# Three attentions carried in two halves of their head groups, each half through all steps alone

## The chip, the cores and the metric

One Trainium2 chip, 8 cores, each with its own engines: TensorE (PE, with PEld for its weight loads), VectorE (DVE), ScalarE (ACT), GpSimd (POOL) and the SyncE queue (SP) for transfers. Every core does two of the 16 batches, with the same program and nothing exchanged. The metric is the device time of the slowest core, in microseconds (us); lower is better.

## The reference

`x` is (16, 128, 128): 16 batches of 128 tokens, 128 features. Four blocks follow one another, each an attention and a feed-forward part with a gated residual:

```python
x = x + tanh(g_xattn[0]) * L0_xattn(layernorm(x), ctx);  x = x + tanh(g_ffn[0]) * L0_ffn(layernorm(x))
x = x + tanh(g_xattn[1]) * L1_xattn(layernorm(x), ctx);  x = x + tanh(g_ffn[1]) * L1_ffn(layernorm(x))
x = x + tanh(g_xattn[2]) * L2_xattn(layernorm(x), ctx);  x = x + tanh(g_ffn[2]) * L2_ffn(layernorm(x))   # fp8 product
x = x + tanh(g_xattn[3]) * L3_xattn(layernorm(x), ctx);  x = x + tanh(g_ffn[3]) * L3_ffn(layernorm(x))

# each attention inside, 16 heads of width 8:
scores = einsum('bhqd,bhkd->bhqk', Q, K);  attn = softmax(scores);  out = einsum('bhqk,bhkd->bhqd', attn, V);  y = out @ Wo
```

L3_xattn holds two attentions: a causal one of x with itself, then one with the context, each with a layer norm and a ReLU, then a small dense layer. The change touches the last three attentions only: that of L2 (called attention 2 in the code), and the two of L3 (attention 3, causal, and attention 4).

## The kernel before

The program of a core is a row of stages; the last, `chain`, holds everything from attention 2 to the store and takes about the last 80 us. It is written out by hand: each engine has a list of calls in order (`run.tensor`, `run.scalar`, `run.vector`, `run.gpsimd`), and semaphores, one per kind of result and batch, join them. `a` is the attention (2, 3, 4), `b` the batch (0, 1) of the core. The two batches are interleaved in every list. `keep_warm(c, pe, n, bank)` (L376) puts n matmuls of zeros, 512 columns each, into TensorE's list where it would otherwise wait.

A head is 8 wide. The 16 heads lie as four groups g of four heads j; head j of a group has the 32 partitions 32j to 32j+31, a "strip": 8 rows of the value rounded, 8 of the rounding error, the running maximum and padding. One batch of one attention goes through these steps (lines of the profile in brackets):

1. `raw`, `queries` (L2082, L2086): transpose, copy to `LT` (ACT), project with the query weights. Attention 3 adds `keys` and `values` (L2090, L2094).
2. `highs` (ACT L2358), `lows` (DVE L2531): rounded part and error into the tile `T`, scaled by 1/std, which POOL computes (`root`, L1999) from the moments (DVE L2501 to L2505).
3. `strips` (PE L2067, four matmuls, one per group, full array) and a copy of all 512 columns to `Qs` (ACT L2377). `key_strips` in attention 3 in the same way.
4. `scores(a, b, n)` (PE L2116): for n = 0 the strips j = 0, 1, for n = 1 the strips j = 2, 3, all four groups: 8 matmuls on 32 rows of the array. The two strips of a call go to two PSUM banks, and n = 0 and n = 1 have different banks. In attention 3 two bf16 matmuls first write the causal mask into the banks (`seed`, L2074).
5. `maxima` (DVE L2544): one reduction over 1024 columns per n; results into `T`.
6. `maxima` on PE (L2067): the strips once more, now with the maxima of all 16 heads, four matmuls; copy to `Qn` (ACT L2385, or DVE L2552 in two places).
7. `weights(a, b, n)` (PE L2133): as scores, with queries and keys exchanged, so that scores minus maximum come out transposed. `exps` (ACT L2390): two of 512 columns for each n.
8. `sums(a, b, n)` (PE L2143): probabilities times values, 9 columns of output per head (8 and the sum), at the output partitions 32j, so only the array's column strips j are used; fp32, two instructions a head, 16 per call. n = 0 has j = 0, 1 and n = 1 has j = 2, 3. One copy of 512 columns to `OS` after both (ACT L2395).
9. `turn` (PE L2150, four transposes), `normalise` (DVE L2561, L2563), `turn_back` (PE L2155), copy (ACT L2399), `result` (PE L2159), `finish` (DVE L2570 or L2572).

Between attention 2 and 3 lies the fp8 product of L2_ffn: DVE rounds the activations with a run of ten small operations (`rounding`), then `rounded` and `product` on PE and ACT, and `product` on DVE. Attention 3's layer norm (`entry`) starts on X after that. After attention 4 comes a tail of small steps for two batches: `last_moments`, `normal`, `first`, `hidden`, `second`, `store`.

`HOME` (L1901) gives every step its PSUM bank by attention and batch; bank 0 is for keep_warm. The scores before, and the sums:

```python
for g in range(4):
    for k in range(2):
        rows = strip(2 * n + k)
        last = pe.matmul(banks[:, k, toks(g)], Qs[b][rows, g, :], Ks[rows, g, toks(b)], start=a != 3, stop=True, skip_group_check=a == 3)
...
for g in range(4):
    for j in (2 * n, 2 * n + 1):
        last = pe.matmul(bank("sums", a, b)[32 * j:32 * j + DK + 1, toks(g)], c.V[a - 1][:, b, 4 * g + j, :], PrT[b][j][:, g, :], ...)
```

## Time and profile before

| | |
|---|---|
| time, median of 3 runs | 217.19 us (216.55 to 234.81) |
| the profiled execution: time, span of its slowest core | 215.97 us, 214.2 us |
| spans of the 8 cores | 211.3 to 214.2 us |
| busy share of the span: PE, PEld, DVE, ACT, POOL | 89%, 67%, 57%, 42%, 26% |
| stage touched | about 130 us to the end |

Busy time of PE counts the matmuls of zeros too: 36.0 us of its 191.0 us over the whole program. The profile is of core 0, the slowest; the other cores were recorded in the same execution and can be asked for one by one. The granted clock is that of TensorE, 1.0 being 2.4 GHz and 0.5 being 1.2 GHz. "Chain" is the chain of waits that ended last. A row's time is from the start of its first instruction to the end of its last one.

### The profile page before, as it was taken

What the parts mean: (1) busy time and instruction counts of PE and PEld (TensorE: products, weight loads), DVE (VectorE), ACT (ScalarE), POOL (GpSimd) and SP (SyncE); (2) the same over time, 40 slices, a digit from 0 to 9 for tenths busy, and PEclk for the clock granted to TensorE, in tenths of its full rate; (3) what the DMA queues carried; (4) which work ended last, traced back from release to release, by engine and by line L of the source; (5) the groups of instructions that cost most, each with busy time, mean ns of one, the idle gap of its engine ahead of it and who ended that gap; (6) DMA issues with size and microseconds to landing.
All of it is one profiled execution on the core that took longest, in us unless ns stands there. A gap on an engine that the chain in (4) does not pass through costs nothing.

```text
span 214.2 us, 4318 instructions; the slowest of 8 cores (211.3 to 214.2 us)
## 1 busy us (share of the span) xinstructions
PE 191.0 (89%) x1637; PEld 143.4 (67%) x1652; DVE 123.1 (57%) x406; ACT 90.8 (42%) x244; POOL 55.3 (26%) x89
## 2 busy tenths in 40 slices
PE   0799979899999999999999999898799998888782
PEld 0577659699999756747978886665356664665342
DVE  1289992578855666365576424713967216824763
ACT  2049994472323433614244223264154563273321
POOL 2200549597895100021020002000242002101330
PEclk9999999999999999999999999658999999999999
DMA  6999999800000059950000000000000000000000
GB/s 119 293 284 326 325 324 342 302 2 3 2 2 3 0 196 392 275 171 0 0 2 3 2 3 0 3 0 0 0 3 0 3 0 0 3 0 3 2 0 25
DMA packets 3908, 18.27 MB, mean 85 GB/s; under 512 B 816, under 2 KB 1200, under 8 KB 3248
## 3 DMA queue, kind: packets, MB, share of 16 engines
q1 hardware_dynamic: 3744, 16.88, 24.7%
q0 software_dynamic: 144, 1.11, 1.6%
q8 instruction: 13, 0.21, 0.4%
q14 instruction: 7, 0.06, 0.1%
HBM read 17.86 MB, written 0.13 MB: 84 GB/s over the span
## 4 chain that ended last, share of the span: by engine, by line
PE 70%; DVE 13%; POOL 5%; issue 5%; ACT 4%; DMA 2%; POOLq 0%; ACTq 0%; DVEq 0%
PE P L376 9%; PE P L2143 6%; PE P L1045 5%; PE P L2067 3%; PE P L1030 3%; PE P L1032 3%; PE P L1031 3%; POOL experts_ew_low L348 3%; PE P L2133 2%; DVE chain_q_strips L2544 2%; PE P L666 2%; PE P L688 2%; PE P L1775 2%; PE P L676 2%; PE P L1797 2%
## 5 line engine op out<-in xcount | busy, mean ns | idle before, releaser
L376 PE MATMUL P<-zeros 128*128 128x512 bf16 x130 | 36.0, 384 | 0.8 <-issue 0.4
L1999 POOL TENSOR_TENSOR rstd<-chain_ve,minus_half 128x1 f32<-128x1 f32 x14 | 7.8, 559 | 60.3 <-DVE chain_ve L2505 60.2
L376 PEld LDWEIGHTS P<-zeros 128*128 128x128 bf16 x142 | 13.6, 103 | 8.5 <-issue 0.3
L2544 DVE TENSOR_REDUCE chain_q_strips<-P 128x8 fp32r<-128x1024 f32 x12 | 14.2, 1222 | 3.9 <-PE P L2116 3.9
L2390 ACT ACTIVATE chain_PrT<-P 128x512 f32<-128x512 f32 x24 | 12.7, 599 | 7.8 <-PE P L2133 7.7
L1086 ACT ACTIVATE experts_gelu<-P 128x256 f32<-128x256 f32 (+1 forms) x24 | 9.0, 382 | 14.9 <-PE P L1032 10.8
L348 POOL TENSOR_TENSOR experts_ew_low<-ew,experts_ew_high 128x704 fp32r<-128x704 f32 x8 | 14.0, 1754 | 0.6
L1030 PE MATMUL P<-experts_x_high,experts_ew_high 128*128 128x256 f32 (+1 forms) x48 | 14.1, 294 | 0.0
L2143 PE MATMUL P<-chain_PrT,V 128*9 128x128 f32 x192 | 13.6, 315 | 0.1
L1032 PE MATMUL P<-experts_x_low,experts_ew_high 128*128 128x256 f32 (+1 forms) x48 | 13.6, 283 | 0.0
L1031 PE MATMUL P<-experts_x_high,experts_ew_low 128*128 128x256 f32 (+1 forms) x48 | 13.6, 282 | 0.0
L1106 DVE TENSOR_TENSOR experts_hidden<-P,experts_gelu 128x256 f32<-128x256 f32 (+1 forms) x24 | 9.8, 421 | 6.4 <-ACT experts_gelu L1086 6.3
L787 ACT ACTIVATE attn_probs<-attn_probs,attn_minus_max 128x128 f32<-128x128 f32 x32 | 12.4, 401 | 0.0
L1045 PE MATMUL P<-ew,experts_hidden 128*128 128x128 f32 (+1 forms) x96 | 11.9, 275 | 0.1
L1045 PEld LDWEIGHTS P<-ew,experts_hidden 128*128 128x128 f32 (+1 forms) x96 | 11.3, 191 | 0.3 <-issue 0.3
L2143 PEld LDWEIGHTS P<-chain_PrT,V 128*9 128x9 f32 x192 | 9.0, 101 | 3.2 <-ACT chain_PrT L2390 0.5
L2561 DVE RECIPROCAL chain_rec<-P 128x16 f32<-128x16 f32 x6 | 1.5, 254 | 16.3 <-PE P L2150 16.3
L2067 PE MATMUL P<-pack_ones,chain_q_strips 128*128 128x128 f32 x48 | 8.7, 306 | 1.4 <-DVE chain_q_strips L2544 1.1
L1030 PEld LDWEIGHTS P<-experts_x_high,experts_ew_high 128*128 128x128 f32 (+1 forms) x48 | 8.7, 180 | 0.3 <-DVE experts_x_low L1096 0.3
L2067 PEld LDWEIGHTS P<-pack_ones,chain_q_strips 128*128 128x128 f32 x48 | 7.0, 206 | 2.9 <-DVE chain_q_strips L2531 0.9
L1031 PEld LDWEIGHTS P<-experts_x_high,experts_ew_low 128*128 128x128 f32 (+1 forms) x48 | 8.6, 180 | 0.0
L1032 PEld LDWEIGHTS P<-experts_x_low,experts_ew_high 128*128 128x128 f32 (+1 forms) x48 | 8.6, 179 | 0.0
(328 smaller groups left out, 443.2 us busy)
## 6 DMA issues: line engine op xcount, KB each, us to landing
ew<-in_ew SPq DMA_DIRECT2D x8, 544.0 KB, 23.4
ew<-in_ew SPq DMA_DIRECT2D x1, 4096.0 KB, 14.9
pack_router<-in_router SPq DMA_DIRECT2D x1, 1360.0 KB, 25.5
router_pack_expert_bias<-in_expert_bias SPq DMA_DIRECT2D x1, 1280.0 KB, 18.0
pack_ones<-in_ones POOLq DMA_DIRECT2D x1, 1088.0 KB, 13.2
pack_attention<-in_attention SPq DMA_DIRECT2D x1, 1024.0 KB, 18.6
pack_rows<-in_rows SPq DMA_DIRECT2D x1, 861.0 KB, 11.6
pack_last<-in_last SPq DMA_DIRECT2D x1, 576.0 KB, 26.5
```

The source lines that it names most:

```text
L348: g.tensor_tensor(c.ew_low[e % RING][:, :], w, high[:, :].bitcast(F32), ALU.subtract).then_inc(c.split_done, 1)
L376: pe.matmul(bank, c.warm[:, 0:128], c.warm[:, :], start=True, stop=True)
L787: last = s.activation(Pr[u % 3][:, n, :], Pr[u % 3][:, n, :], ACT.Exp, bias=nmx[u][:, n:n + 1], accum_out=tot[u][:, n:n + 1])
L1030: pe.matmul(dst, wh, xh[:, :], start=True, stop=False)
L1031: pe.matmul(dst, wl, xh[:, :], start=False, stop=False)
L1032: last = pe.matmul(dst, wh, xl[:, :], start=False, stop=True)
L1045: last = pe.matmul(down_bank(e)[:, toks(b)], Hd[e % 2][0:rows(f), f, toks(b)], w[0:rows(f), e, at:at + 128], start=(f == 0), stop=(f == LAST))
L1106: v.tensor_tensor(Hd[e % 2][0:rows(f), f, :], up_bank(n)[0:rows(f), NTOK:2 * NTOK], G[n % 2][0:rows(f), :], ALU.mult)\
L2067: last = pe.matmul(dst[:, toks(g)], tile[:, g, :, :, :].rearrange("p j r d -> p (j r d)"), c.identr[:, :], start=True, stop=True)
L2143: last = pe.matmul(bank("sums", a, b)[32 * j:32 * j + DK + 1, toks(g)], c.V[a - 1][:, b, 4 * g + j, :], PrT[b][j][:, g, :], start=True, st ...
L2390: s.activation(PrT[b][2 * n + k][:, :, :].rearrange("p g q -> p (g q)"), pair(f"weights{n}", a, b)[:, k, :], ACT.Exp)\
L2544: last = v.tensor_reduce(where, c.P[:, low:high + 1, :].rearrange("p j (g k) -> p j g k", g=4), AX.X, ALU.max, negate=True)
```

## The change

n now counts halves of the groups: n = 0 is groups 0 and 1 with all four strips j, n = 1 groups 2 and 3. Every step that was done once for all groups (`strips`, `key_strips`, `maxima`, the copies to `Qs`, `Qn`, `Ks`, `OS`, and `turn`, `normalise`) is now two steps of half the size, with a semaphore each, and each half goes on alone. `rec`, `ON` and the reductions follow. The number of matmuls, of exps and of reductions is as before.

```diff
         def scores(a, b, n):
-            pe.wait_ge(qs_done[b], a - 1)
+            pe.wait_ge(qs_done[n][b], a - 1)
             if a == 3:
-                pe.wait_ge(ks_done[b], 1)
+                pe.wait_ge(ks_done[n][b], 1)
+                seed(pair(f"scores{n}", a, b), 0)
+            some_scores(a, b, n, 0).then_inc(half_way, 1)
+            begun.append(("scores", a, b, n))
+
+        def scores_rest(a, b, n):
+            pe.wait_ge(half_way, begun.index(("scores", a, b, n)) + 1)
+            some_scores(a, b, n, 2).then_inc(s_full[n][b], 1)
+
+        def some_scores(a, b, n, first):
+            banks, Ks = pair(f"scores{n}", a, b), c.Ks[a - 1]
+            for k in range(2):
+                for j in (first, first + 1):
+                    g, rows = 2 * n + k, strip(j)
+                    last = pe.matmul(banks[:, j % 2, toks(2 * k + j // 2)], Qs[b][rows, g, :], Ks[rows, g, toks(b)],
+                                     start=a != 3, stop=True, skip_group_check=a == 3)
+            return last
...
         def sums(a, b, n):
-            pe.wait_ge(exp_done[n][b], 2 * (a - 1))
+            pe.wait_ge(exp_done[b], 4 * (a - 2) + 2 * n + 2)
-            for g in range(4):
-                for j in (2 * n, 2 * n + 1):
+            for k in range(2):
+                g = 2 * n + k
+                for j in range(4):
-                    last = pe.matmul(bank("sums", a, b)[32 * j:32 * j + DK + 1, toks(g)], c.V[a - 1][:, b, 4 * g + j, :],
-                                     PrT[b][j][:, g, :], start=True, stop=True)
+                    last = pe.matmul(bank(f"sums{n}", a, b)[32 * j:32 * j + DK + 1, toks(g)], c.V[a - 1][:, b, 4 * g + j, :],
+                                     PrT[b][2 * n + j % 2][:, 2 * k + j // 2, :], start=True, stop=True)
```

`weights` and `weights_rest` are built as `scores` and `scores_rest`. A call of either pair is now two phases of four matmuls: first the strips 0 and 1, then, after a wait for the first phase's end (`half_way`), the strips 2 and 3, because strips 0 and 2 now share a bank, and 1 and 3. In TensorE's list another step mostly stands between the two phases.

The lists of all engines are written anew. TensorE's for attention 4 begins (before, then after):

```
strips(4,0) queries(4,1) warm 2 scores(4,0,1) scores(4,0,0) strips(4,1) warm 3 scores(4,1,0) warm 3 maxima(4,0) scores(4,1,1) warm 1 weights(4,0,0) weights(4,0,1) ...
strips(4,0,0) result(3,1) strips(4,0,1) scores(4,0,0) warm 1 scores_rest(4,0,0) scores(4,0,1) raw(4,1) warm 1 scores_rest(4,0,1) queries(4,1) warm 1 maxima(4,0,0) warm 3 weights(4,0,0) ...
```

Over the whole stage keep_warm's matmuls go from 72 to 59. On ScalarE and VectorE: the copies to `Qn` that VectorE had (two) go to ScalarE; the maxima of a half are reduced before `whole_queries(1)` and `lows(4, 1)` in attention 4, and before `key_lows(1)` and `lows(3, 1)` in attention 3; `finish(2, 1)` and its moments now stand behind `rounding(0)`, and `entry(3, 0)` before `rounding(1)`; `turned_back(a, 0)` stands before the last exp of batch 1 (attention 2, 4). Banks in `HOME` are dealt out anew, and three semaphores per batch for the moments become one. In the tail, `normal_last(1)` moves ahead of `hidden(0)` on ScalarE and some calls change places on VectorE.

## Rows read from the trace of the kernel before

**Rows 1.** span and mean granted clock of cores (core: span, clock)

```profile
core 0: 214.2 us, clock 0.976
core 1: 212.2 us, clock 1.000
...
core 6: 211.3 us, clock 1.000
```

**Rows 2.** the chain that ended last, core 0: start, time to next step, engine, tile, line, count

```profile
140.15 1.88 PE P L2143 x16
...
168.99 0.59 PE P L2067 x4
...
172.89 0.59 PE P L2133 x8
...
175.30 0.98 PE P L2143 x16
```

**Rows 3.** stretches of core 0: busy us (count) of PE, PEld, DVE, ACT, POOL; granted clock; DMA

```profile
129.00:136.00 7.00, 6.52 (x59) 4.33 (x57) 4.14 (x9) 2.54 (x6) 1.48 (x6) 1.00 0.00 0
136.00:147.00 11.00, 10.64 (x109) 7.47 (x110) 2.61 (x3) 5.41 (x11) 0.13 (x1) 0.54 0.01 1
```

**Rows 4.** the same stretches of core 6

```profile
129.00:136.00 7.00, 6.52 (x58) 4.29 (x57) 4.10 (x10) 2.54 (x6) 1.48 (x6) 1.00 0.00 0
136.00:147.00 11.00, 9.55 (x119) 6.62 (x121) 4.47 (x9) 6.31 (x13) 0.12 (x1) 1.00 0.01 1
```

**Rows 5.** timeline, core 1, TensorE: start, us, engine, line, operation, shapes, count

```profile
132.25 0.66 PE L2067 MATMUL P<-pack_ones,chain_q_strips 128*128 128x128 f32 x4
132.75 0.82 PE L376 MATMUL P<-zeros 128*128 128x512 bf16 x3
133.59 0.66 PE L2116 MATMUL P<-Ks,chain_Qs 32*128 32x128 f32 x8
...
135.68 0.69 PE L2116 MATMUL P<-Ks,chain_Qs 32*128 32x128 f32 x16
...
167.56 1.70 PE L2143 MATMUL P<-chain_PrT,V 128*9 128x128 f32 x32
169.20 0.61 PE L2074 MATMUL P<-later,identb 128*128 128x512 bf16 x2
```

**Rows 6.** timeline, core 1, ScalarE

```profile
132.95 0.58 ACT L2377 CAST chain_Qs<-P 128x512 fp32r<-128x512 f32 x1 [0.77 <-PE P L2067]
...
138.79 2.07 ACT L2390 ACTIVATE chain_PrT<-P 128x512 f32<-128x512 f32 x4 [0.75 <-PE P L2133]
...
146.41 0.27 ACT L2399 COPY chain_ONT<-P 128x128 f32<-128x128 f32 x1 [1.00 <-PE P L2155]
```

**Rows 7.** timeline, core 1, VectorE

```profile
134.29 4.67 DVE L2544 TENSOR_REDUCE chain_q_strips<-P 128x8 fp32r<-128x1024 f32 x4 [1.73 <-PE P L2116]
...
147.25 0.35 DVE L2570 SCALAR_TENSOR_TENSOR pack_first<-P,pack_rows,pack_first 128x128 f32<-128x128 f32 x1 [0.51 <-PE P L2159]
...
149.27 0.35 DVE L2520 TENSOR_SCALAR xb<-pack_first,chain_mv,rstd 128x128 bf16<-128x128 f32 x1
...
151.45 0.34 DVE L2520 TENSOR_SCALAR xb<-pack_first,chain_mv,rstd 128x128 bf16<-128x128 f32 x1
...
154.27 0.29 DVE L2501 BATCH_NORM_STATS2 chain_stats<-pack_first 128x6 f32<-128x128 f32 x1
...
156.88 0.28 DVE L2501 BATCH_NORM_STATS2 chain_stats<-pack_first 128x6 f32<-128x128 f32 x1
```

**Rows 8.** timeline, core 1, VectorE, later

```profile
174.79 0.29 DVE L2572 TENSOR_TENSOR chain_t_out<-P,pack_rows 128x128 f32<-128x128 f32 x1 [2.05 <-PE P L2159]
...
177.89 0.29 DVE L2572 TENSOR_TENSOR chain_t_out<-P,pack_rows 128x128 f32<-128x128 f32 x1 [0.72 <-PE P L2159]
...
193.83 0.29 DVE L2572 TENSOR_TENSOR chain_t_out<-P,pack_rows 128x128 f32<-128x128 f32 x1 [2.05 <-PE P L2159]
...
196.87 0.29 DVE L2572 TENSOR_TENSOR chain_t_out<-P,pack_rows 128x128 f32<-128x128 f32 x1 [0.42 <-PE P L2159]
```

More of the change, by code:

```diff
@@ L2137, in sums, with some_weights @@
+        def some_weights(a, b, n, first):
+            banks, Ks = pair(f"weights{n}", a, b), c.Ks[a - 1]
+            for k in range(2):
+                for j in (first, first + 1):
+                    g, rows = 2 * n + k, strip(j)
+                    last = pe.matmul(banks[:, j % 2, toks(2 * k + j // 2)], Ks[rows, g, toks(b)], Qn[b][rows, g, :],
+                                     start=a != 3, stop=True, skip_group_check=a == 3)
+            return last
         def sums(a, b, n):
-            pe.wait_ge(exp_done[n][b], 2 * (a - 1))
+            pe.wait_ge(exp_done[b], 4 * (a - 2) + 2 * n + 2)
@@ L2301, in _ @@
[L2301 to L2315 removed]
+        keep_warm(c, pe, 4, idle)
+        rounded(1)
+        strips(3, 0, 0)
+        key_strips(0, 0)
+        product(1)
@@ new lines, in _ @@
+        pe.wait_ge(v_done[0], 1)
+        strips(3, 0, 1)
+        key_strips(0, 1)
+        scores(3, 0, 0)
+        pe.wait_ge(qs_done[1][0], 2)
+        raw(3, 1)
+        scores_rest(3, 0, 0)
+        scores(3, 0, 1)
+        keys(1)
+        queries(3, 1)
+        scores_rest(3, 0, 1)
+        maxima(3, 0, 0)
+        values(1)
+        key_strips(1, 0)
+        weights(3, 0, 0)
+        strips(3, 1, 0)
+        pe.wait_ge(v_done[1], 1)
+        key_strips(1, 1)
+        maxima(3, 0, 1)
+        weights_rest(3, 0, 0)
@@ new lines, in _ @@
+        pe.wait_ge(qs_done[0][1], 2)
+        strips(3, 1, 1)
+        scores(3, 1, 0)
+        pe.wait_ge(ks_done[1][1], 1)
+        weights(3, 0, 1)
+        scores_rest(3, 1, 0)
+        weights_rest(3, 0, 1)
+        scores(3, 1, 1)
+        sums(3, 0, 0)
+        scores_rest(3, 1, 1)
+        maxima(3, 1, 0)
+        sums(3, 0, 1)
+        turn(3, 0, 0)
+        weights(3, 1, 0)
+        maxima(3, 1, 1)
+        weights_rest(3, 1, 0)
+        pe.wait_ge(on_done[0], 3)
+        turn(3, 0, 1)
@@ new lines, in _ @@
+        weights(3, 1, 1)
+        turn_back(3, 0)
+        weights_rest(3, 1, 1)
+        result(3, 0)
+        sums(3, 1, 0)
+        raw(4, 0)
+        sums(3, 1, 1)
+        pe.wait_ge(lt_done[0], 3)
+        turn(3, 1, 0)
+        queries(4, 0)
+        turn(3, 1, 1)
+        keep_warm(c, pe, 2, idle)
+        turn_back(3, 1)
+        keep_warm(c, pe, 1, idle)
+        strips(4, 0, 0)
+        result(3, 1)
+        strips(4, 0, 1)
+        scores(4, 0, 0)
+        keep_warm(c, pe, 1, idle)
@@ new lines, in _ @@
+        scores_rest(4, 0, 0)
+        pe.wait_ge(out_taken[1], 2)
+        scores(4, 0, 1)
+        raw(4, 1)
+        keep_warm(c, pe, 1, idle)
+        scores_rest(4, 0, 1)
+        queries(4, 1)
+        keep_warm(c, pe, 1, idle)
+        maxima(4, 0, 0)
+        keep_warm(c, pe, 3, idle)
+        weights(4, 0, 0)
+        strips(4, 1, 0)
+        weights_rest(4, 0, 0)
+        strips(4, 1, 1)
+        keep_warm(c, pe, 1, idle)
+        maxima(4, 0, 1)
+        scores(4, 1, 0)
+        keep_warm(c, pe, 1, idle)
@@ new lines, in _ @@
+        scores_rest(4, 1, 0)
+        weights(4, 0, 1)
+        pe.wait_ge(exp_done[0], 10)
+        scores(4, 1, 1)
+        weights_rest(4, 0, 1)
+        sums(4, 0, 0)
+        scores_rest(4, 1, 1)
+        maxima(4, 1, 0)
+        sums(4, 0, 1)
+        weights(4, 1, 0)
+        maxima(4, 1, 1)
+        weights_rest(4, 1, 0)
+        pe.wait_ge(o_taken[1][0], 3)
+        turn(4, 0, 0)
+        weights(4, 1, 1)
+        turn(4, 0, 1)
+        weights_rest(4, 1, 1)
+        turn_back(4, 0)
+        sums(4, 1, 0)
@@ L2316, in _ @@
+        result(4, 0)
+        sums(4, 1, 1)
+        turn(4, 1, 0)
+        turn(4, 1, 1)
+        keep_warm(c, pe, 2, idle)
         turn_back(4, 1)
@@ L2716, in _ @@
         second_moments(1)
+        hidden(0)
         second_normal(1)
-        hidden(0)
         hidden(1)
```

518 lines of the change are left out of this document (255 added, 263 removed).

## The prediction

> **What bounds the kernel now.** I read the cores first. Two classes start the last stage about a microsecond apart; core 1 stands for the late one (212.2 us at clock 1.000), core 6 for the early ones (211.3), and core 0 is of the early class but ends last, at 214.2 [rows 1]. The stretches say why: in 136 to 147 us core 0 was granted 0.54 of the clock (some 10 us at 1.2 GHz instead of 2.4), core 6 the full clock. Both had been busy 6.52 of the 7.00 us before, so busy time before the fall does not tell them apart [rows 3, 4]. The fall costs 214.2 - 211.3 = 2.9 us.
>
> Then the chain. It runs through TensorE for most of the stage, in short groups: four strip matmuls 0.59 us, eight score matmuls 0.59, sixteen of the sums 0.98 [rows 2]. TensorE hands on to ScalarE or VectorE and waits for a copy, a maximum or an exp. So two sums matter: TensorE's own work, and the length of one pass from strips to `finish`. I work in core 1, whose clock is whole.
>
> **TensorE's work, part by part.** Sums: the pairs of column strips advance together. Sixteen instructions take 0.98 us, eight steps of two at 0.11 and about 0.1 for leaving [rows 2]. Where a call on strips 0, 1 stands right before one on strips 2, 3, the 32 take 169.20 - 167.56 = 1.64 us and not 1.96 less one leaving, 1.86: two steps in which all four strips ran at once [rows 5]. So four strips can, and a new call is four steps, 0.54: 12 calls save 12 x 0.44 = 5.3 us.
>
> Scores and weights: 24 calls of eight become 48 phases of four. Eight matmuls are four steps of two, 0.59 [rows 2]; a phase is two steps, 0.59 - 0.22 = 0.37. But two old calls side by side ran on four strips at once, 16 in about the time of 8 (0.69 against 0.66 to the last end) [rows 5], and five such pairs are in the old lists. Old: 24 x 0.59 - 5 x 0.53 = 11.5. New: 48 x 0.37 = 17.8. Cost: 6.3 us.
>
> Strips, maxima, turns and key strips: 20 groups of four become 40 of two. Each added group pays one change of the array's shape: four strips take 132.75 - 132.25 = 0.50 before a full-array matmul [rows 5] and 0.59 before one on strips [rows 2], so 0.09; 20 x 0.09 = 1.8 us. Fillers: three matmuls of 512 bf16 columns take 0.82, two of the causal mask, of the same shape, 0.61 [rows 5], so one more is 0.21, and 13 fewer are 2.7 us. Together -5.3 + 6.3 + 1.8 - 2.7 = 0.1: TensorE has as much to do as before.
>
> Counted in the lists, changes of the array's shape rise from 51 to 89. The rows put 0.09 us on each, 38 x 0.09 = 3.4 us, which is inside the terms above. The Trainium skill (TensorEngine Tiling (Array Packing), Tiling Modes, Key Properties) says that changing the tiling mode drains TensorE; the trace agrees with 0.09 us a change. By that rule, with each drain on the path, 3.4 us would go, about all that I expect to gain.
>
> **The length of a pass.** Handing over costs 0.04 us after the last matmul's end (132.25 + 0.66 to ScalarE's 132.95; 133.59 + 0.66 to VectorE's 134.29) [rows 5, 6, 7]. Copies: 512 columns 0.58, 128 columns 0.27 [rows 6], so 256 lie at 0.37. A maximum of 1024 columns is unchanged, four in 4.67 [rows 7], four exps 2.07 [rows 6]. I walked both batches through the new lists of all engines with these prices.
>
> Attention 2: the first scores start at 133.2, not 133.6, as only half of Qs must be there, but the second phase gives that back, and VectorE's first maximum starts as before (134.3). Its half then goes on alone: exps of batch 0 from 138.0 (138.8), `finish(2, 0)` at 145.0 instead of 147.25 [rows 7]. Batch 1 gains nothing: its last exp now stands behind `turned_back(2, 0)`, and its `finish` stays at 148.3.
>
> The fp8 product: VectorE does `normal` and `rounding` in 151.45 - 149.27 = 2.2 us a batch [rows 7]. Batch 0's rounding starts at 147.05, behind `normalise(2, 1, 1)`; `finish(2, 1)` waits behind it to 149.3, hidden by the rounding. `entry(3, 0)` comes at 151.6, not 154.27, but its `lows` wait behind `rounding(1)`, which ends 0.3 later than before; `entry(3, 1)` comes at 156.6 (156.88) [rows 7]. Batch 0 is 2 us early, batch 1 not.
>
> Attention 3: from here TensorE is busy without a gap to about 171. First maximum 157.4, first exp 162.3, `finish(3, 0)` at 171.9 (174.79), `finish(3, 1)` at 176.1 (177.89) [rows 8]. Attention 4: batch 0's first maximum no longer waits for `lows(4, 1)`; `finish(4, 0)` at 189.8 (193.83), `finish(4, 1)` at 193.2 (196.87) [rows 8]. The tail has the same work; it follows `finish(4, 1)`: -3.7 us.
>
> Costed at nothing: ScalarE's extra copies (each split one costs 2 x 0.37 - 0.58 = 0.16 us, 20 of them 3.2 us, and two whole ones from VectorE) and VectorE's split `normalise` (0.4 us in each of six). ScalarE is busy 5 to 6 of 11 us [rows 3, 4], so its gaps cover them. Without that cover up to 3.2 + 1.2 = 4.4 us would come on top, since exps queue behind the copies. The 24 waits on `half_way` have no row. Below: nothing, where another step fills them. Above: a phase's second start and matmul, 0.16 + 0.27, and 0.04 for handing over, less the 0.37 it has anyway, 0.1 each, 2.4 us. I take nothing, since a step stands between in most.
>
> **The sum.** Core 1: 212.2 - 3.7 = 208.5; around the span lie 215.97 - 214.2 = 1.8 us, so 210.3 with a whole clock. A fall like core 0's (some core of eight is likely to have one again, since the lists leave as many short waits) puts 2.9 on either class: 211.3 - 3.7 + 2.9 = 210.5, or 211.4, so 212.3 to 213.2. The median shown, 217.19, is 1.2 over the profiled execution and the lowest run 0.6 over; I add half a microsecond: 212.8 to 213.7, of which I take 213.0 us.
>
> **Rivals.**
> - A, the forecast: passes shorter by 3.7 us, one fall of the clock. 211.5 to 215; chance 0.42.
> - B, no fall: 210.3 and 0.5 is 210.8. For it: half of attention 2's waits move; core 6 with the same 6.52 us of work had none. Against: the reason for core 0's fall is not seen in any row. 0.20.
> - C, TensorE's list is the bound: with 0.1 us more work nothing is won; the exposed `half_way` waits and copies take back what the overlap gives. 213.0 + 3.7 = 216.7. This is also where the rule on drains leads: 213.0 + 3.4 = 216.4. For it: attention 3's TensorE has no gap to hide them in. Against: the chain of before leaves TensorE for VectorE and ScalarE at each step. 0.26.
> - D, on the other side: a fall of the clock in attention 3 also. Ten microseconds at half clock hold what takes 10 x 0.98/1.88 = 5.2 at full (sixteen sums 1.88 against 0.98 [rows 2]), so it costs 4.8 where TensorE never waits; with the fall in attention 2 that gives 213.0 + 4.8 = 217.8, and with half of C's 3.4 us 219.5. With all of C and a third fall it is over 221.5. It decides from the point where one core has two falls. For it: new short phases and fewer fillers. 0.12.
>
> **The numbers.** Faster by over 2% means under 212.85, slower over 221.5; about that much a measurement can tell from no change. Faster: all of B and half of A, 0.43. Slower: half of D, with what is not thought of, 0.10. The rest 0.47. The range, 210 to 217.8, holds A, B and C with their unknown costs and leaves out most of D.
>
> **What would show it.** Right: sums of 16 instructions in 0.54 us; first maximum of attention 2 still near 134.3 in core 1; `finish(2, 0)` 2 us earlier and `finish(2, 1)` not; `finish(4, 1)` 3 to 4 us earlier; a phase of four 0.37. Wrong: sums still 0.98 (then the four strips don't run together and 5 us of work return); gaps of TensorE on `half_way`; ScalarE without gaps while exps wait; a core with a clock under 1.000 in attention 3 or 4.

## The result and the profile after

The changed kernel takes 218.70 us by the median (218.26 to 220.73, 6 runs), the kernel before beside it 216.87 (216.03 to 238.57): ratio 1.0103 [1.0064, 1.0141]. That is within 2%, but slower where 213.0 had been forecast, and above the range of 210 to 217.8. (In some executions of any of these kernels cores of one die or both show a mean clock of about 0.8 to 0.9, and the slowest core is some 15 us or more longer; ratios leave out these and others well above the fastest of their kernel, medians hold them all, and where too few are left there is no ratio.)

The cores of the changed kernel: span and mean granted clock.

```profile
core 0: 213.3 us, clock 0.960
core 1: 213.0 us, clock 0.964
core 2: 211.4 us, clock 0.968
core 3: 212.1 us, clock 0.968
core 4: 216.9 us, clock 0.929
...
core 7: 212.0 us, clock 0.968
```

No core is at 1.000, where five were before, cores 1 and 6 among them [rows 1]. The page of the slowest, core 4: busy times, TensorE's clock in 40 slices, the chain.

```profile
PE 199.8 (92%) x1639; PEld 145.8 (67%) x1639; DVE 123.3 (57%) x416; ACT 94.8 (44%) x266; POOL 55.3 (25%) x89
...
PEclk9999999999999999999999999555899999755999
...
PE 77%; DVE 11%; POOL 5%; issue 3%; DMA 2%; ACT 1%; POOLq 0%; DVEq 0%; ACTq 0%
```

Stretches of core 4, columns as in [rows 3] (the clock stands behind POOL's busy time):

```profile
129.00:136.00 7.00, 6.58 (x53) 4.25 (x51) 3.93 (x10) 2.77 (x8) 2.63 (x8) 1.00 0.00 0
136.00:147.00 11.00, 10.94 (x85) 7.42 (x84) 3.13 (x6) 5.63 (x13) 0.13 (x1) 0.51 0.00 1
147.00:158.00 11.00, 10.40 (x67) 5.02 (x67) 7.23 (x35) 3.48 (x11) 1.74 (x4) 0.71 0.01 1
...
176.00:187.00 11.00, 10.57 (x102) 6.70 (x101) 6.67 (x20) 6.08 (x17) 1.99 (x4) 1.00 0.01 1
187.00:201.00 14.00, 14.00 (x120) 8.72 (x119) 5.84 (x17) 5.78 (x14) 0.55 (x1) 0.52 0.01 1
```

A share c of the clock over t us holds 2(1 - c)t us at 1.2 GHz: 0.49 x 22 + 0.29 x 22 = 17.2 us in attention 2 and 0.48 x 28 = 13.4 in attention 4. Before, the worst core had 10 us, in attention 2 alone [rows 3]. In the changed kernel all eight cores fall in attention 2, for 7 to 17 us, and five of them again in attention 4, for 3 to 14. It is not this execution alone: in each of the six, every core's mean clock is 0.984 or lower.

Where the clock is whole, the new pieces are as short as they were meant to be. TensorE on core 3, ahead of its fall (start, us):

```profile
136.39 0.44 PE L2135 MATMUL P<-Ks,chain_Qs 32*128 32x128 f32 x4
136.76 0.44 PE L2078 MATMUL P<-pack_ones,chain_q_strips 128*128 128x128 f32 x2
...
139.89 0.62 PE L2170 MATMUL P<-chain_PrT,V 128*9 128x128 f32 x16
140.45 0.94 PE L2159 MATMUL P<-chain_Qn,Ks 32*128 32x128 f32 x8
```

A phase of four leaves after 136.76 - 136.39 = 0.37 us, the sixteen instructions of the sums after 140.45 - 139.89 = 0.56, where they had 0.98 [rows 2].

### The profile page after: what moved, and what is told of

The parts are those of the page before. It is cut to its first block, busy times and chain, and to the rows that moved or that the text cites. A ratio compares the mean times of both kernels' runs of the same rounds, so it can differ in the third digit from the quotient of the medians.

```text
span 216.9 us, 4341 instructions; the slowest of 8 cores (211.4 to 216.9 us)
## 1 busy us (share of the span) xinstructions
PE 199.8 (92%) x1639; PEld 145.8 (67%) x1639; DVE 123.3 (57%) x416; ACT 94.8 (44%) x266; POOL 55.3 (25%) x89
## 4 chain that ended last, share of the span: by engine, by line
PE 77%; DVE 11%; POOL 5%; issue 3%; DMA 2%; ACT 1%; POOLq 0%; DVEq 0%; ACTq 0%
PE P L376 9%; PE P L2159 5%; PE P L1045 5%; PE P L2078 4%; PE P L2170 4%; PE P L2135 3%; PE P L2177 3%; PE P L1030 3%; PE P L1032 3%; PE P L1031 3%; POOL experts_ew_low L348 3%; PE P L666 2%; PE P L688 2%; PE P L2085 2%; PE P L1775 2%
## 5 line engine op out<-in xcount | busy, mean ns | idle before, releaser
L376 PE MATMUL P<-zeros 128*128 128x512 bf16 x129 | 37.5, 392 | 0.0
L2655 DVE TENSOR_REDUCE chain_q_strips<-P 128x8 fp32r<-128x1024 f32 x12 | 14.5, 1222 | 12.5 <-PE P L2135 12.3
L2467 ACT ACTIVATE chain_PrT<-P 128x512 f32<-128x512 f32 x24 | 13.6, 599 | 6.8 <-PE P L2159 6.7
L2159 PE MATMUL P<-chain_Qn,Ks 32*128 32x128 f32 x96 | 13.4, 367 | 0.2
L2159 PEld LDWEIGHTS P<-chain_Qn,Ks 32*128 32x128 f32 x96 | 9.6, 245 | 6.0 <-issue 4.3
L787 ACT ACTIVATE attn_probs<-attn_probs,attn_minus_max 128x128 f32<-128x128 f32 x32 | 12.4, 401 | 0.0
L2078 PE MATMUL P<-pack_ones,chain_q_strips 128*128 128x128 f32 x48 | 11.4, 330 | 0.0
L2170 PE MATMUL P<-chain_PrT,V 128*9 128x128 f32 x192 | 10.8, 365 | 0.0
L2135 PE MATMUL P<-Ks,chain_Qs 32*128 32x128 f32 x96 | 9.9, 315 | 0.4 <-ACT chain_Qs L2454 0.3
L2078 PEld LDWEIGHTS P<-pack_ones,chain_q_strips 128*128 128x128 f32 x48 | 8.2, 214 | 2.7 <-DVE chain_q_strips L2642 0.8
L2135 PEld LDWEIGHTS P<-Ks,chain_Qs 32*128 32x128 f32 x96 | 6.9, 199 | 4.5 <-issue 2.8
L2678 DVE RECIPROCAL chain_rec<-P 128x8 f32<-128x8 f32 x12 | 2.5, 208 | 11.3 <-PE P L2177 11.1
```

The source lines that it names most:

```text
L376: pe.matmul(bank, c.warm[:, 0:128], c.warm[:, :], start=True, stop=True)
L2078: last = pe.matmul(dst[:, toks(g)], tile[:, g, :, :, :].rearrange("p j r d -> p (j r d)"), c.identr[:, :], start=True, stop=True)
L2135: last = pe.matmul(banks[:, j % 2, toks(2 * k + j // 2)], Qs[b][rows, g, :], Ks[rows, g, toks(b)], start=a != 3, stop=True, skip_group_che ...
L2159: last = pe.matmul(banks[:, j % 2, toks(2 * k + j // 2)], Ks[rows, g, toks(b)], Qn[b][rows, g, :], start=a != 3, stop=True, skip_group_che ...
L2170: last = pe.matmul(bank(f"sums{n}", a, b)[32 * j:32 * j + DK + 1, toks(g)], c.V[a - 1][:, b, 4 * g + j, :], PrT[b][2 * n + j % 2][:, 2 * k ...
L2467: s.activation(PrT[b][i][:, :, :].rearrange("p h q -> p (h q)"), pair(f"weights{i // 2}", a, b)[:, i % 2, :], ACT.Exp)\
```

## The experiments

I measure on VectorE, from one event to the next, so that cores which start the stage at different times compare: the first maximum of attention 2 (M2), `finish(2, 0)`, the first maximum of attention 3 (M3), `finish(3, 1)`, `finish(4, 1)`. Before, on core 1: 134.29, 147.25 [rows 7], M3 as in the row below, 177.89 and 196.87 [rows 8].

```profile
159.72 1.23 DVE L2544 TENSOR_REDUCE chain_q_strips<-P 128x8 fp32r<-128x1024 f32 x1 [0.17 <-PE P L2116]
```

In the changed kernel core 4 shows M2, `finish(2, 0)`, M3, `finish(3, 1)` and `finish(4, 1)` at

```profile
133.55 3.49 DVE L2655 TENSOR_REDUCE chain_q_strips<-P 128x8 fp32r<-128x1024 f32 x3 [1.90 <-PE P L2135]
...
149.00 0.35 DVE L2687 SCALAR_TENSOR_TENSOR pack_first<-P,pack_rows,pack_first 128x128 f32<-128x128 f32 x1 [2.27 <-PE P L2186]
...
161.91 1.23 DVE L2655 TENSOR_REDUCE chain_q_strips<-P 128x8 fp32r<-128x1024 f32 x1
...
180.65 0.29 DVE L2689 TENSOR_TENSOR chain_t_out<-P,pack_rows 128x128 f32<-128x128 f32 x1 [0.86 <-PE P L2186]
...
201.90 0.29 DVE L2689 TENSOR_TENSOR chain_t_out<-P,pack_rows 128x128 f32<-128x128 f32 x1 [0.86 <-PE P L2186]
```

Theory F: the halves are shorter as forecast, and the fall of the clock takes that back, since it comes on every core and the slowest counts. Rival S: the halves themselves give nothing. The runs, with the profiled execution's cores (of eight) that were at half clock in attention 2 and in attention 4; "idle" are one-matmul calls of `keep_warm` added or taken away:

| run | edit | att. 2 | att. 4 | median us | ratio to before |
|---|---|---|---|---|---|
| before | | 2 | 0 | 216.9 | |
| after | | 8 | 5 | 218.7 | 1.0103 |
| before_fill2 | before, 4 idle in 2 | 0 | 0 | 214.9 | 0.9942 |
| before_thin | before, 7 fewer in 2 | 8 | 2 | 220.5 | 1.0116 |
| early2 | after, 6 idle in 2, early | 7 | 6 | 223.3 | 1.0306 |
| early24 | and 6 in 4 | 5 | 2 | 223.7 | none |
| fill2 | after, 11 idle in 2, later | 7 | 6 | 223.5 | 1.0242 |
| fill24 | and 9 in 4 | 6 | 4 | 225.9 | 1.0415 |
| hold2 | after, those 6 and 11 in 2 | 0 | 6 | 217.7 | 1.0071 |
| hold24 | hold2, and 6 in 4 | 0 | 0 | 219.5 | none |
| mid24 | after, 11 in 2 spread, 6 in 4 | 7 | 0 | 217.2 | 1.0005 |
| sums_pairs | after, sums in another order of strips | 6 | 6 | 218.8 | none |
| only3 | halves in attention 3 alone | 4 | 0 | 226.6 | 1.0494 |
| only3_fill | and 4 idle in 2 | 2 | 0 | 217.2 | 1.0047 |
| only3_order | and the products in the old order | 4 | 0 | 219.1 | 1.0121 |
| after_order | after, products in the old order | 7 | 6 | 222.9 | 1.0337 |
| new34 | halves in 3 and 4, 4 idle in 2 | 4 | 6 | 219.3 | 1.0124 |
| new34_fill | and 6 idle in 4 | 4 | 0 | 218.6 | 1.0080 |

The counts are of one execution each and leave out falls elsewhere: one core of only3 and one of early24 fell for 27 us in attention 3. Over all executions with no core below 0.88, the cores whose mean clock was under 0.99 were 0 to 6 in the kernel before (2.7 on average of 71 executions), all eight in each of four of before_thin, none in twelve of before_fill2, and in mid24 seven in the profiled execution but one to four in the nine others.

### The clock alone, on the kernel before

before_fill2:

```diff
         scores(2, 0, 0)
         keep_warm(c, pe, 1, idle)
+        keep_warm(c, pe, 1, idle)
+        keep_warm(c, pe, 1, idle)
         scores(2, 1, 1)
...
+        keep_warm(c, pe, 1, idle)
         maxima(2, 0)
...
         maxima(2, 1)
+        keep_warm(c, pe, 1, idle)
```

> The kernel before with 4 more matmuls of zeros in attention 2, around the scores and maxima, where cores 0 and 3 fell to half clock. Theory F: no core falls in attention 2; slowest span 212.5 to 213.5 instead of 214.2, time 1 us under the kernel before. Theory S: 4 x 0.21, up to 0.8 us slower or hidden, no less.

before_thin:

```diff
         strips(2, 0)
-        keep_warm(c, pe, 3, idle)
...
         scores(2, 0, 0)
-        keep_warm(c, pe, 1, idle)
...
         maxima(2, 0)
-        keep_warm(c, pe, 3, idle)
```

> The kernel before with 7 matmuls of zeros less, those between the first strips, scores, maxima and weights of attention 2; they fill waits there, so no other work is taken away or moved. Theory F (the clock falls when TensorE has little but short matmuls and waits there, with the old order too): all or most cores fall to half clock from about 136 us for 7 us or more; spans 213.5 to 216, time 1.5 to 3 us above the kernel before. Theory S: no change, as waits are waits; within 0.5 us.

before_fill2 took 214.88 us, ratio 0.9942 [0.9896, 0.9988], and again, as before_fill2_again, 214.72, ratio 0.9926 [0.9903, 0.9949]; its cores:

```profile
core 0: 212.1 us, clock 1.000
...
core 3: 213.2 us, clock 0.996
core 4: 212.9 us, clock 1.000
```

before_thin took 220.45, ratio 1.0116 [1.0004, 1.0228], every core at half clock from 136 to 138 us on for 7 to 10 us, and two again at 188 to 191. Nothing but matmuls of zeros was changed. Four more take the falls away and make the kernel 1.3 to 1.6 us faster; seven fewer make every core fall and the kernel some 2.5 us slower, though that interval nearly reaches 1.

### More idle matmuls in the changed kernel

early2 (the other four behind `strips(2, 1, 1)`, `maxima(2, 0, 1)`, `weights_rest(2, 0, 0)` and `sums(2, 0, 0)`; early24 has six more in attention 4):

```diff
+        keep_warm(c, pe, 1, idle)
         scores(2, 0, 0)
...
         maxima(2, 0, 0)
+        keep_warm(c, pe, 1, idle)
```

fill2 (one beside each of eleven calls from `maxima(2, 0, 1)` to `sums(2, 1, 1)`; fill24 has nine more in attention 4):

```diff
+        keep_warm(c, pe, 1, idle)
         maxima(2, 1, 1)
+        keep_warm(c, pe, 1, idle)
         sums(2, 0, 1)
+        keep_warm(c, pe, 1, idle)
         turn(2, 0, 0)
```

> The changed kernel with 6 more matmuls of zeros in attention 2, but before and between the first scores, maxima and weights (133 to 141 us), ahead of where the clock falls; the 11 of the run fill2 stood behind that place and came to run at half clock. Theory F: falls in attention 2 go in most cores; those in attention 4 stay. Most spans 209 to 212; time 215 to 218. Theory S: 6 x 0.21 = up to 1.3 us slower than the changed kernel's 218.7, and the place makes no difference.

> As early2, with 6 more in attention 4 between its second scores and the first turns. Theory F: most cores keep the clock to the end; spans 209.5 to 211.5, time 211.5 to 214, faster than the kernel before. Theory S: up to 2.5 us slower than the changed kernel.

> The changed kernel with 11 more matmuls of zeros (512 columns, 0.21 us each) in TensorE's list for attention 2, one each ahead of or behind the short steps from the second half's maxima to the last sums. Theory F (falls of the clock take the gain; the new order is 3 to 4 us shorter at the whole clock): the fall in attention 2, which every core has after the change (6.8 to 17 us at half), gets shorter or goes; mean clock of most cores over 0.975 instead of 0.96; time 1 to 3 us under the changed kernel's 218.7, 215.5 to 217.5. Theory S (the new order gains nothing even at the whole clock, its short phases cost it): the fillers come on top, 0 to 2.3 us slower than the changed kernel, whatever the clock.

> The same fillers in attention 2 and 9 more in the second half of attention 4, where five of eight cores fell to half clock a second time. Theory F: neither fall is left on most cores; spans near 209 to 210.5, time 211 to 213.5. Theory S: 20 fillers of 0.21 us on the path, up to 4.2 us slower than the changed kernel.

All four expectations missed, those of F and those of S, and none was faster than the changed kernel: 223.25 (ratio 1.0306 [1.0236, 1.0376]), 223.73, 223.46 (1.0242 [1.0167, 1.0317]) and 225.85 us (1.0415 [1.0354, 1.0477]). In early2 the falls moved, to 140 to 147 us on all cores but one; in fill2 and fill24 most still began at 136 to 140. Some grew, and an idle matmul that lies in one takes 0.61 us from start to end in place of 0.38 (early2, core 0). But single cores kept the clock, and they show what the halves are worth. Core 1 of early24, at 0.998, spans 209.7 us, with M2, `finish(2, 0)`, M3, `finish(3, 1)` and `finish(4, 1)` at

```profile
133.88 3.58 DVE L2667 TENSOR_REDUCE chain_q_strips<-P 128x8 fp32r<-128x1024 f32 x3 [1.80 <-PE P L2135]
...
146.14 0.35 DVE L2699 SCALAR_TENSOR_TENSOR pack_first<-P,pack_rows,pack_first 128x128 f32<-128x128 f32 x1 [1.39 <-PE P L2186]
...
158.13 1.23 DVE L2667 TENSOR_REDUCE chain_q_strips<-P 128x8 fp32r<-128x1024 f32 x1
...
176.86 0.29 DVE L2701 TENSOR_TENSOR chain_t_out<-P,pack_rows 128x128 f32<-128x128 f32 x1 [0.86 <-PE P L2186]
...
194.69 0.29 DVE L2701 TENSOR_TENSOR chain_t_out<-P,pack_rows 128x128 f32<-128x128 f32 x1 [0.68 <-PE P L2186]
```

That is 60.8 us from M2 to `finish(4, 1)`, where the kernel before has 62.6. With its twelve idle matmuls more early24 has 71 in the stage, and the kernel before 72, so it isn't their number that makes the difference. So S is ruled out. In place of F alone a second question stood: can the clock be held, and at what price?

### The sums through two strips at a time

```diff
-            for k in range(2):
+            for k, first in ((0, 0), (1, 0), (0, 2), (1, 2)):
                 g = 2 * n + k
-                for j in range(4):
+                for j in (first, first + 1):
```

> The changed kernel with one part undone: the sums of a half go through the column strips 0 and 1 first and then 2 and 3, so at most two (and at the turn four) run at once. A call of 16 instructions should take 0.87 instead of 0.56 us, 12 calls. Theory F, in the form that TensorE's work packed into less time is what lets the clock fall: longer sums keep the clock better, and the time stays or gets shorter, up to 1 us. Theory S: 12 x 0.3 = up to 3.7 us slower, the clock as in the changed kernel.

218.76 us (215.31 to 219.01, 4 runs), no ratio; six of eight cores fall in attention 2 and six in attention 4 all the same. But the edit did not do what it was meant to. On core 3, at the whole clock:

```profile
139.69 0.64 PE L2170 MATMUL P<-chain_PrT,V 128*9 128x128 f32 x16
140.26 0.94 PE L2159 MATMUL P<-chain_Qn,Ks 32*128 32x128 f32 x8
```

The sixteen instructions leave after 0.57 us, not 0.87, and 0.56 in the changed kernel: in this order too the four strips overlap. So the run changes next to nothing, and whether four strips at once let the clock fall stays untested.

### Attention 3 alone

only3, TensorE's list against that of the kernel before (ScalarE and VectorE in the same way; only3_fill has four `keep_warm` calls in attention 2 too, three where before_fill2 has them and one a call later, behind `scores(2, 1, 1)`):

```diff
-        scores(3, 0, 1)
-        strips(3, 1)
+        strips(3, 0, 1)
+        key_strips(0, 1)
+        scores(3, 0, 0)
+        pe.wait_ge(qs_done[1][0], 2)
+        raw(3, 1)
+        scores_rest(3, 0, 0)
```

> Attention 3 alone goes in the new way (halves, two phases, sums on four strips, its own banks and order); attentions 2 and 4 are those of the kernel before, and the products between 2 and 3 stand as in the changed kernel. Theory F (the gain in attention 3 is real at the whole clock, and what takes the gain of the whole change is the clock, which falls on every core in attention 2 of the new way): attention 2 is again the old one, so the clock in it is as in the kernel before (most cores at 1.000, one to three at 0.976 to 0.996); from entry(3,1) to finish(3,1) 19.6 us in place of 21.0 on a core at the whole clock; spans some 1.5 to 2 us under those of the kernel before, about 215 us by the median (ratio 0.990 to 0.996). Theory S (the new way itself is no shorter, its terms in attention 3 are given back in its own waits): 217 us, ratio 1.00 or above, with clocks as in the kernel before. A third outcome: the clock falls in attention 3 of the new way on many cores, which would say that it is the kind of work that lets it fall and not the place: 218 us or more.

> The run only3 with the four idle matmuls in attention 2 that kept the clock of the kernel before whole (after the first scores of batch 0 and of batch 1, ahead of maxima(2,0), after maxima(2,1)). Theory F: nearly all cores at 1.000 through attention 2, and the shorter attention 3 on top: 213.3 us (214.9 of the filled kernel before less 1.5), the fastest of all, ratio 0.985 to 0.990. Theory S: the filled kernel before, 214.9 us, at best. If the work of the new attention 3 lets the clock fall by itself: cores with half clock at 157 to 175 us and a median of 217 or more.

> The kernel before with its four idle matmuls in attention 2, here beside only3_fill on the same chip, so that the two differ in attention 3 alone. All theories: 214.5 to 215.2 us, ratio about 0.994, nearly all cores at the whole clock.

only3 took 226.56 us, ratio 1.0494 [1.0467, 1.0520]: in every execution one to three cores span 223 to 226 us. Core 6 in the profile (span 224.9):

```profile
153.00:160.00 7.00, 6.26 (x35) 3.33 (x36) 5.12 (x24) 3.66 (x12) 1.17 (x3) 1.00 0.01 2
160.00:174.00 14.00, 13.70 (x66) 8.74 (x65) 4.75 (x8) 5.01 (x13) 1.45 (x3) 0.52 0.00 0
```

The clock stayed at 1.2 GHz from 160.7 us for 27 us, and the span is 12 to 13 us over that of cores 0 and 1 at the whole clock. That is the third outcome in kind, but on one to three cores, not on many. With the four idle matmuls in attention 2 (only3_fill) the time is 217.18, ratio 1.0047 [1.0018, 1.0077], and whole-clock cores of the profile span 212.4 to 213.7, no less than in before_fill2_again. The segments of its core 3 say why:

```profile
134.06 4.67 DVE L2636 TENSOR_REDUCE chain_q_strips<-P 128x8 fp32r<-128x1024 f32 x4 [1.73 <-PE P L2137]
...
147.86 0.35 DVE L2668 SCALAR_TENSOR_TENSOR pack_first<-P,pack_rows,pack_first 128x128 f32<-128x128 f32 x1 [0.58 <-PE P L2212]
...
159.68 1.23 DVE L2636 TENSOR_REDUCE chain_q_strips<-P 128x8 fp32r<-128x1024 f32 x1
...
178.41 0.29 DVE L2670 TENSOR_TENSOR chain_t_out<-P,pack_rows 128x128 f32<-128x128 f32 x1 [0.86 <-PE P L2212]
```

M3 to `finish(3, 1)` takes 178.41 - 159.68 = 18.73 us, and 177.89 - 159.72 = 18.17 before, 0.56 more. `finish(3, 0)` comes sooner, 14.40 us after M3 where it was 15.07; batch 1 pays for it. What is gained stands ahead of M3: `finish(2, 0)` to M3 takes 11.82 us for 12.47. On a whole-clock core of only3 that leaves 62.47 us from M2 to `finish(4, 1)`, 0.1 less than before and not the 1.5 to 2 expected.

The other part lies in attention 2, and it is the idle matmul that stands elsewhere. M2 to `finish(2, 0)` takes 147.86 - 134.06 = 13.80 us in only3_fill and 148.31 - 135.23 = 13.08 on core 1 of before_fill2_again. TensorE on that core, and below it on core 3 of only3_fill:

```profile
137.05 0.69 PE L2116 MATMUL P<-Ks,chain_Qs 32*128 32x128 f32 x16
137.67 0.39 PE L376 MATMUL P<-zeros 128*128 128x512 bf16 x1
```

```profile
135.67 0.66 PE L2137 MATMUL P<-Ks,chain_Qs 32*128 32x128 f32 x8
136.26 0.39 PE L376 MATMUL P<-zeros 128*128 128x512 bf16 x1
136.58 0.66 PE L2137 MATMUL P<-Ks,chain_Qs 32*128 32x128 f32 x8
```

Put between the two calls of scores, it parts a pair that ran on four strips at once: 137.67 - 137.05 = 0.62 us for both, and 137.18 - 135.67 = 1.51 with the idle one between them, up to the next step. So only3_fill and before_fill2_again do not differ in attention 3 alone, as its expectation says, and new34 below has the same attention 2 as only3_fill.

I took the order of the products for the reason, and was wrong. only3_order, on VectorE, from only3_fill (on TensorE and ScalarE `rounded(1)` and `product(1)` go forward as before; after_order is the same edit on the changed kernel, with nine more idle matmuls in that stretch):

```diff
+        finish(2, 1)
+        product_moments(1)
         product_normal(0)
         rounding(0)
-        finish(2, 1)
-        product_moments(1)
-        product(0)
         product_normal(1)
-        entry(3, 0)
         rounding(1)
+        product(0)
+        entry(3, 0)
```

> The run only3_fill with one thing put back: the products between attentions 2 and 3 stand in the order of the kernel before on TensorE, ScalarE and VectorE, so finish(2,1) goes ahead of rounding(0) and rounding(1) ahead of product(0) and entry(3,0), and the thirteen idle matmuls fewer of the changed kernel become four fewer. Theory O (what takes the gain of attention 3 alone is the order of the products: finish(2,1) waits behind rounding(0), and batch 1 enters attention 3 1.1 us later, at 158.86 on core 3 of only3_fill where 157.77 stood): entry(3,1) at 157.3 to 157.8, finish(3,1) 19.6 us later at about 177.2, spans some 1.2 us under those of only3_fill at the whole clock, so 211.5, and 213.5 us by the median, ratio 0.985 to 0.990, the fastest of all. Theory P (order is no matter, the four strips' attention gives nothing with an attention of the old kind behind it): spans of 212.8 as in only3_fill, 215 us or more. By the theory on the clock, more idle matmuls between the attentions also leave fewer cores with a fall at 156 to 161: at most one in ten.

> The changed kernel with the products between attentions 2 and 3 in the order of the kernel before on TensorE, ScalarE and VectorE, with nine more idle matmuls in that stretch. Theory O: on a core at the whole clock batch 1 enters attention 3 about 1 us earlier and the span is 208.5 in place of 209.5. Theory F: the clock still falls in attention 2 on every core, since nothing before 145 us is changed, and the slowest core still sets the time: 217 to 219 us, ratio 1.00 to 1.01; were the clock no matter, 1 us under the changed kernel in every case.

only3_order took 219.10, ratio 1.0121 [1.0092, 1.0150]; after_order 222.92, ratio 1.0337 [1.0290, 1.0383]. `entry(3, 1)` came sooner, as meant, but M3 later, since it hangs on batch 0: it follows `entry(3, 0)` by 5.7 us in early24 (152.44 to 158.13) and by 5.6 in after_order (154.96 to 160.59). The one core of after_order that kept the clock shows M2, `finish(2, 0)`, `finish(2, 1)`, M3, `finish(3, 1)` and `finish(4, 1)`:

```profile
135.00 3.49 DVE L2655 TENSOR_REDUCE chain_q_strips<-P 128x8 fp32r<-128x1024 f32 x3 [1.90 <-PE P L2135]
...
145.57 0.35 DVE L2687 SCALAR_TENSOR_TENSOR pack_first<-P,pack_rows,pack_first 128x128 f32<-128x128 f32 x1 [1.40 <-PE P L2186]
148.97 0.35 DVE L2687 SCALAR_TENSOR_TENSOR pack_first<-P,pack_rows,pack_first 128x128 f32<-128x128 f32 x1 [1.39 <-PE P L2186]
160.59 1.23 DVE L2655 TENSOR_REDUCE chain_q_strips<-P 128x8 fp32r<-128x1024 f32 x1 [2.08 <-PE P L2135]
...
179.31 0.29 DVE L2689 TENSOR_TENSOR chain_t_out<-P,pack_rows 128x128 f32<-128x128 f32 x1 [0.86 <-PE P L2186]
...
195.95 0.29 DVE L2689 TENSOR_TENSOR chain_t_out<-P,pack_rows 128x128 f32<-128x128 f32 x1 [0.67 <-PE P L2186]
```

From `finish(2, 0)` to M3 it takes 15.0 us with the old order in the new kernel, 12.0 with the new one (early24), and 12.5 in the kernel before. Attentions 2 and 4 are in after_order those of the changed kernel, with no idle matmul added inside them: their segments are 10.57 and 16.64 us.

### Attentions 3 and 4, and holding the clock

new34 is the changed kernel with the lists of attention 2 from only3_fill, near those of before_fill2:

```diff
-        strips(2, 0, 0)
-        strips(2, 0, 1)
...
-        scores(2, 0, 0)
-        strips(2, 1, 0)
-        scores_rest(2, 0, 0)
+        strips(2, 0)
...
         scores(2, 0, 1)
+        strips(2, 1)
+        scores(2, 0, 0)
```

new34_fill adds six calls in attention 4, the six of early24, which hold24 and mid24 have too:

```diff
         strips(4, 1, 0)
+        keep_warm(c, pe, 1, idle)
...
         weights_rest(4, 0, 1)
+        keep_warm(c, pe, 1, idle)
```

> Attentions 3 and 4, the products between and the end are those of the changed kernel; attention 2 alone is that of the kernel before, with the four idle matmuls that held its clock. Segments on VectorE at the whole clock, from other runs: from the last finish of attention 1 to finish(2,0) 19.1 us (only3_fill), to the first maximum of attention 3 11.8, to finish(3,1) 18.7, to finish(4,1) 16.6 (after_order) to 17.8 (early24), where the kernel before has 18.3, 12.5, 18.2 and 19.0: 66.2 to 67.4 in place of 68.0, so spans of 210.4 to 211.6 where the clock stays. Theory C1 (the fall of the clock in attention 4 follows on that in attention 2): hardly any core falls at 185 to 193, and the median is 213 to 214, ratio 0.985 to 0.990. Theory C2 (the work of attention 4 in halves lets the clock fall by itself): half clock for 3 to 14 us at 185 to 193 on most cores although attention 2 held, spans of 212 to 215 on these, 216 to 218 us by the median, ratio 1.00 or a little above.

> The run new34 with six idle matmuls in attention 4, where early24 had them (1.1 us longer there at the whole clock, since 17.8 stood for 16.6). If the place of the idle matmuls decides, the cores that fell at 185 to 193 in new34 hold: 214 us. If the work in halves lets it fall whatever stands beside it: as new34 or 1 to 3 us above.

new34: 219.3 us, ratio 1.0124 [1.0102, 1.0146]. On its core 1, whole, M2 to `finish(4, 1)` takes 61.0 us. Core 3:

```profile
136.00:147.00 11.00, 10.13 (x128) 6.96 (x127) 4.16 (x8) 6.05 (x12) 0.12 (x1) 1.00 0.01 1
...
178.00:185.00 7.00, 6.92 (x64) 4.60 (x62) 4.31 (x10) 3.42 (x10) 1.42 (x3) 0.99 0.01 2
185.00:199.00 14.00, 13.87 (x113) 8.38 (x109) 5.70 (x17) 6.11 (x15) 0.95 (x2) 0.52 0.00 1
```

Its clock held in attention 2 and fell in attention 4: C2, not C1. The fall comes with the new attention 4 and needs no earlier one. With six idle matmuls (new34_fill, 218.61, ratio 1.0080 [1.0046, 1.0114]) no core of the profile falls in attention 4, so the work in halves can keep the clock too. What is left there are four cores in attention 2, which differs from that of before_fill2 by the banks, the place of one idle matmul and one wait.

hold2 is the changed kernel with the six of early2 and the eleven of fill2, hold24 has the six in attention 4 as well, and mid24 lacks six of hold24's seventeen in attention 2. hold2 in one place:

```diff
         weights_rest(2, 0, 0)
+        keep_warm(c, pe, 1, idle)
+        keep_warm(c, pe, 1, idle)
         scores(2, 1, 1)
...
         sums(2, 0, 0)
+        keep_warm(c, pe, 1, idle)
+        keep_warm(c, pe, 1, idle)
```

> The changed kernel with seventeen idle matmuls in attention 2, the six of early2 and the eleven of fill2 together, so that hardly any wait of TensorE there is left open. Theory F: if the clock can be held in the new attention 2 at all, fewer than two of eight cores fall at 136 to 147; the seventeen cost 17 x 0.21 = 3.6 us where TensorE is what is waited for, so that segment gives nothing (spans 210 to 212) and the fall in attention 4 stays: 216 to 219 us. If the cores fall there as before: 222 us or more, and it is not the open time of TensorE that lets the clock fall.

> The run hold2 with the six idle matmuls in attention 4 that kept its clock in new34_fill: the changed kernel with twenty-three idle matmuls. Theory F and C2 together: nearly no core falls in attention 2 (hold2) nor in attention 4 (new34_fill). Segments at the whole clock: to finish(2,0) 19.3 us (hold2), to the first maximum of attention 3 12.2, to finish(3,1) 18.7, to finish(4,1) 17.8, 68.0 us in all where the kernel before has 68.0: spans of 212, about 214.5 us by the median as the filled kernel before, ratio 0.990 to 0.996. That is, holding the clock costs what the halves give. If falls remain on many cores: 217 or more.

> As hold24 with eleven idle matmuls in attention 2 in place of seventeen (six early, five late). Where the clock still holds, the segment to finish(2,0) is 1.3 us shorter and the median 213 us, the fastest of all; where it does not, falls at 136 to 146 on one to three cores and 216 to 218 us. By early2 (six: all but one core fell) and hold2 (seventeen: none) I give the second more.

hold2, 217.72, ratio 1.0071 [1.0047, 1.0094]: no core of the profile falls in attention 2. Core 2 still falls in attention 4:

```profile
136.00:147.00 11.00, 10.78 (x114) 6.71 (x119) 3.64 (x7) 6.40 (x16) 0.12 (x1) 1.00 0.00 1
185.00:199.00 14.00, 13.65 (x117) 8.64 (x119) 5.65 (x17) 5.98 (x14) 0.55 (x1) 0.52 0.00 1
```

hold24 falls nowhere in the profile (spans 211.0 to 213.6). On its core 0 M2, `finish(2, 0)` and `finish(4, 1)` stand at

```profile
133.27 3.58 DVE L2678 TENSOR_REDUCE chain_q_strips<-P 128x8 fp32r<-128x1024 f32 x3 [1.81 <-PE P L2135]
...
147.21 0.35 DVE L2710 SCALAR_TENSOR_TENSOR pack_first<-P,pack_rows,pack_first 128x128 f32<-128x128 f32 x1 [1.74 <-PE P L2186]
...
195.98 0.29 DVE L2712 TENSOR_TENSOR chain_t_out<-P,pack_rows 128x128 f32<-128x128 f32 x1 [0.68 <-PE P L2186]
```

62.71 us from M2 to `finish(4, 1)`, and 62.58 in the kernel before: holding the clock costs all that the halves give. Two of its seven executions, with every core at 0.996 or more, took 214.04 and 215.39 us, as the filled kernel before does; in the others two to four cores were at 0.968 or lower, and its median is 219.47 (no ratio). mid24, six idle matmuls fewer, 217.18, ratio 1.0005 [0.9966, 1.0044]: seven cores of the profiled execution fall again in attention 2, though in the others only one to four cores are under 0.99, near what its expectation gave.

By the median the fastest of all kernels run is thus before_fill2, the kernel before with four idle matmuls more, at 0.9926 [0.9903, 0.9949].

## Why the prediction was wrong

At the whole clock, step by step (us; "after" from after_order's core 0 and early24's core 1, each where its code is that of the changed kernel):

| segment | before | predicted | after |
|---|---|---|---|
| M2 to `finish(2, 0)` | 12.96 | 10.7 | 10.57 |
| `finish(2, 0)` to M3 | 12.47 | 12.4 | 11.99 |
| M3 to `finish(3, 1)` | 18.17 | 18.7 | 18.73 |
| `finish(3, 1)` to `finish(4, 1)` | 18.98 | 17.1 | 16.64 |
| all | 62.58 | 58.9 | 57.93 |

Around these segments little changes: M2 comes 0.16 us later behind the last result of attention 1, and the end 0.3 us sooner behind `finish(4, 1)`.

- **Pieces of TensorE's work.** Sums 0.56 for 0.54, a phase 0.37 for 0.37: the sizes are right. The reading behind the first, that strips advance in pairs in the order of the instructions, is not borne out: it gives 0.87 for the order of sums_pairs, which took 0.57. Two slips in the sums matter to nothing: two calls side by side save 0.59 - 0.03 = 0.56 by the rows, not 0.53, and all of B and half of A are 0.41, not 0.43.
- **The pass.** 4.65 us shorter at the whole clock for 3.7 predicted, with the sign of each segment right, attention 3's included. Batch 1's result of attention 2 gained nothing, as predicted, even where it doesn't wait behind `rounding(0)` (`finish(2, 1)` 13.97 us behind M2 in after_order, 13.97 before). The waits on `half_way` and ScalarE's extra copies cost nothing that shows, as taken. What the prediction doesn't say is how much of this hangs on the thirteen idle matmuls left out. Early24, with twelve put back, takes 60.81 us: 2.88 of the 4.65 are gone, 0.2 to 0.3 a matmul, where four cost the kernel before 0.12 (13.08 for 12.96). That points to less slack on TensorE in the new lists.
- **Rival C and the drains.** At the whole clock nothing of the 3.4 us is seen, though the changes of the array's shape are in the list. The Trainium skill (TensorEngine Tiling (Array Packing), Tiling Modes, Key Properties) says that a change of tiling mode drains TensorE; the trace doesn't speak against it, but as a loss of time on the path no run shows it.
- **The step that failed** is the term for the clock: "A fall like core 0's", one, at 2.9 us. Core 4 takes 149.00 - 133.55 = 15.45 us for the first segment, 4.88 over 10.57, and, as the first fall reaches past `finish(2, 0)`, 161.91 - 149.00 = 12.91 for the second, 0.92 over 11.99. The last takes 201.90 - 180.65 = 21.25, 4.61 over 16.64. That is 10.4 us, and 216.9 - 10.4 = 206.5 is its span without. The price of a microsecond at half clock was near: 2.9 for 10 predicted, 5.80 for 17.2 and 4.61 for 13.4 measured, 0.34 each; over all eight cores it is 0.31 to 0.37. Their number was not. I had one on one core; there are thirteen on eight.
- **Rival D** had the mechanism, with 0.12: a second fall on one core, from which it decides against the gain. It put it into attention 3, with both at 10 us and the second at 4.8, and so came to 217.8, the edge of the range. The fall came in attention 4 (in attention 3 in only3), both were longer, and the second cost 4.6 for 13.4 us, less for each than D had. B's argument, that core 6 with the same work did not fall, was the weak point: two cores of eight already fell in a kernel whose margin seven idle matmuls use up (before_thin), and the change takes away thirteen and puts shorter groups in their place. The chances for the clock should have been drawn over eight cores, of which the slowest counts.

Shown by runs: that the halves are shorter at the whole clock; that falls of the clock take more than that; that four idle matmuls help the kernel before. The 57.93 us are put together from two runs, as no core of the changed kernel kept its clock. Open: what in the new lists lets the clock fall. It is no one place alone (only3, new34); the four strips of the sums are untested, as sums_pairs left them at once; and that the missing thirteen idle matmuls are the reason is argued, not shown. Their place counts as well as their number: eleven in the later half of attention 2 did not hold the clock (fill2), eleven spread over it held it on most cores in most executions (mid24), seventeen on all cores of the profile (hold2).

## What to carry to other kernels

Write the saving at the whole clock and the price of the clock as two terms, and count the second over all cores, from the granted clock of each in each stretch: the metric takes the core that fell longest. Where some cores of a tuned kernel already fall, its list has no margin, and before any shortening of passes it is worth trying a few idle matmuls in the kernel as it is. Compare variants by segments between the same two events on cores whose clock stayed whole, not by medians, to see what an edit is worth. Look in the trace whether an edit did what it was meant to, before its time is read: sums_pairs left the sums as long as they were, and one idle matmul a call too late in only3_fill parted two calls that had overlapped.
